# A six-layer transformer stack on one core: layer norms by halves, early table loads, time mixing by feature half, unused products on TensorE

**Trace summary.** How to read it: one execution, slowest core, us unless ns; L and a number is a source line. 1 busy time by engine, 2 the same in 40 slices (tenths; PEclk the granted TensorE clock), 3 DMA queues, 4 the chain that set the end, 5 groups by cost and what they waited for, 6 DMA issues and landing times.

```text
span 1370.4 us, 25414 instructions
## 1 busy us (share of the span) xinstructions
PE 1241.2 (91%) x8951; PEld 650.2 (47%) x8952; DVE 1019.9 (74%) x2279; ACT 909.4 (66%) x1083; POOL 256.5 (19%) x199
## 2 busy tenths in 40 slices
PE   7859989999999999779999649999999999999746
PEld 3536634444444446436666411455554555555323
DVE  3317889999999982269999469788888888871666
ACT  2316756667667666447776182899999889998614
POOL 1212203333310000029998141000000000000000
PEclk9969989999999999989999865899999999999875
DMA  4788896666555401106665856143434444300000
GB/s 145 227 252 271 263 232 152 140 172 158 139 137 118 94 2 65 39 1 191 210 209 192 216 136 133 33 89 70 94 67 92 80 79 90 68 2 24 1 0 16
DMA packets 101260, 160.99 MB, mean 117 GB/s; under 512 B 9072, under 2 KB 57712, under 8 KB 100640
## 3 DMA queue, kind: packets, MB, share of 16 engines
q1 hardware_dynamic: 99664, 158.13, 45.3%
q10 hardware_dynamic: 1488, 1.42, 0.4%
HBM read 114.34 MB, written 45.18 MB: 116 GB/s over the span
## 4 chain that ended last, share of the span: by engine, by line
PE 78%; DVE 8%; issue 6%; ACT 3%; DMA 3%; SPq 2%; POOL 0%; POOLq 0%; DVEq 0%; ACTq 0%
PE PS L559 17%; PE PS L514 17%; PE PS L546 16%; PE PS L282 7%; PE PS L291 6%; PE PS L538 4%; DMA Pz<-in_ctxT 2%; PE PS L945 2%; PE PS L816 1%; ACT Pz L679 1%; SPq L451 1%; PE PS L419 1%; PE PS L876 1%; DVE Pz L602 1%; ACT Pz L681 1%
## 5 line engine op out<-in xcount | busy, mean ns | idle before, releaser
L681 ACT ACTIVATE Pz<-PS 128x1024 f32<-128x1024 f32 x488 | 483.8, 1019 | 144.4 <-PE PS L546 143.9
L602 DVE CUSTOM_DVE_ANT_0 Pz<-PS,Tz 128x512 bf16<-128x512 f32 x512 | 334.8, 689 | 75.9 <-PE PS L514 75.6
L514 PE MATMUL PS<-Kz,Qz 96*128 96x512 bf16 x1024 | 368.9, 401 | 19.7 <-DMA Qz<-q_parts 11.1
L546 PE MATMUL PS<-Qz,Kz 99*128 99x256 bf16 x2048 | 330.1, 275 | 5.8 <-ACT Pz L679 3.0
L599 DVE TENSOR_REDUCE mx<-PS 128x1 f32<-128x512 f32 x448 | 289.6, 687 | 13.8 <-PE PS L514 13.1
L559 PE MATMUL PS<-Pz,Vz 128*17 128x256 f32 x4096 | 271.5, 383 | 0.2 <-ACT Pz L681 0.2
L546 PEld LDWEIGHTS PS<-Qz,Kz 99*128 99x128 bf16 x2048 | 195.1, 98 | 132.4 <-issue 15.0
L514 PEld LDWEIGHTS PS<-Kz,Qz 96*128 96x128 bf16 x1024 | 99.7, 98 | 179.6 <-DVE mx L602 69.3
L559 PEld LDWEIGHTS PS<-Pz,Vz 128*17 128x17 f32 x4096 | 94.2, 96 | 141.3 <-issue 50.1
L685 ACT ACTIVATE PS<-Tz 128x1024 f32<-128x1024 bf16 x120 | 123.4, 1028 | 3.8
L538 PE MATMUL PS<-Tz,identb 128*128 128x512 bf16 x272 | 104.8, 385 | 3.9 <-ACT Pz L681 3.7
(11 more groups left out here) (218 smaller groups left out, 1244.9 us busy)
## 6 DMA issues: line engine op xcount, KB each, us to landing
k_parts<-Pz SPq DMA_DIRECT2D x192, 128.0 KB
Kz<-k_parts SPq DMA_DIRECT2D x64, 384.0 KB, 4.8
v_ones<-Pz SPq DMA_DIRECT2D x32, 544.0 KB, 4.6
Vz<-v_ones SPq DMA_DIRECT2D x64, 272.0 KB, 6.1
Pz<-in_ctxT SPq DMA_DIRECT2D x32, 512.0 KB, 4.2
Kz<-k_parts SPq DMA_DIRECT2D x64, 256.0 KB, 5.6
Kz<-k_parts SPq DMA_DIRECT2D x64, 128.0 KB, 5.9
Pz<-in_mask_pieces SPq DMA_DIRECT2D x16, 512.0 KB, 7.0
```

What stands on the lines that cost most here:

```text
L514: e.matmul(PS[:, unit_bank(L, k, u) if bank is None else bank, :], Qz[0:ROWS, o:o + 128], Kz[b][0:ROWS, hh, c * CH:c * CH + CH], start=Tru ...
L546: m = e.matmul(PS[:, bank, o:o + T], Kz[b][0:KROWS, hh, i * 128:i * 128 + 128], Qz[0:KROWS, q:q + T], start=(L == 0), stop=True, skip_grou ...
L602: e.tensor_tensor_reduce(junk[:, u % 3, :], ps, masks[:, tt, c * CH:c * CH + CH], 1.0, LOWEST, ALU.add, ALU.max, to).then_inc(sem("at_seen ...
L681: m = e.activation(probs(i), PS[:, 2 * (i % 2):2 * (i % 2) + 2, :].rearrange("p a n -> p (a n)"), ACT.Exp)
```

**Timings so far.**

| | before |
|---|---|
| three runs, median (lowest to highest) | 1369.26 us (1368.49 to 1371.78) |
| the profiled execution, its own time | 1372.2 us |
| its span, first to last instruction | 1370.4 us |
| mean granted TensorE clock | 0.931 |
| busy: PE, DVE, ACT, POOL | 91 %, 74 %, 66 %, 19 % |

**Reference program.**

```python
x = x + _L0_xattn_ref(_layernorm(x), ctx, ctx, wq, wk, wv, wo, rel_bias)   # 16 heads of 16, relative bias
x = x + _L0_attn_ref(_layernorm(x), W_in, conv_w, conv_b, W_x, A_log, ...) # selective scan, 512 channels, 16 states
x = x + _L0_ffn_ref(_layernorm(x), W_r, W_k, W_v, mu_r, mu_k)              # sigmoid(xr W_r) * (relu(xk W_k)^2 W_v)
x = x + _L1_xattn_ref(_layernorm(x), ctx, ctx, mask, Wq, bq, ...)          # 16 heads, masked
x = x + _L1_attn_ref(_layernorm(x), time_decay, time_first, ...)           # time mixing, below
x = x + _L1_ffn_ref(_layernorm(x), w_gate, w_up, w_down)                   # products of 8-bit rounded values
```

```python
wkv_t = (e1 * aa + e2 * vt) / (e1 * bb + e2 + 1e-06)
aa = e1b * aa + e2b * vt ;  bb = e1b * bb + e2b
out   = (sigmoid(x @ recep_w) * wkv) @ out_w
```

**Patch.**

- `ln_dve` is split: `ln_half` makes the statistics of two row blocks, and is called for rows 0 and 1 before the sum of rows 2 and 3 is added, then for the others. POOL raises 128x2 twice. DVE waits for the first of the two before blocks 0 and 1 and for the second before 2 and 3. PE transposes row block by row block, both feature halves of each.
- `keep_busy` issues products of the identity with itself (bf16, 128x512) into a PSUM bank that nobody reads: 3, 4 and 8 in `fin`, 5 after each layer norm's transposes but the first, 10 after the `ssm` projection, 17 ahead of the first `mix` product, 14 after its projection, 8 after `tm`'s four products, 32 after its projection, and in `ff` 8 and 12 ahead of the third and fourth block's transposes and 4 behind each of these.
- `table_of` runs a function on one column, whose result nobody reads, ahead of the wait for the first real use; the table is loaded there.
- `tm_dve_exponents` replaces the first half of `tm_dve_decay`: its pieces stand in the two waits of each early part of `fin_dve_part`. ACT's exponentials move from unit `NT - 6` to `NT - 12`. `e1` and `e2` are multiplied by the inverted denominator beforehand, which takes L1268's two operations out of `tm_dve` and puts four of 128x256 into the last attention step.
- `tm_dve` waits for single instructions instead of all: half 0's chain no longer waits for half 1's scans.
- `ff`: rounding, its limits and ACT's subtraction by two halves of the rows; steps whose result is needed late (L1339, L1366) move behind the limits.

```diff
+        def ln_half(e, k, h):
+            rows = (2 * h, 2 * h + 1)
+            for r in rows:
+                mark(e.bn_stats(stats[:, r, :], x[:, r, :]))
+            settle(e)
+            for r in rows:
+                mark(e.bn_aggr(mv[:, r, :], stats[:, r, :]))
+            settle(e)
+            e.tensor_scalar(vare[:, 2 * h:2 * h + 2], mv[:, 2 * h:2 * h + 2, 1], EPS, None, ALU.add)\
+                .then_inc(sem("ln_var"), 1)
...
         def ln_dve(e, k, transposed=True):
             for r in range(RT):
-                mark(e.bn_stats(stats[:, r, :], x[:, r, :]))
-            settle(e)
-            for r in range(RT):
-                mark(e.bn_aggr(mv[:, r, :], stats[:, r, :]))
-            settle(e)
-            e.tensor_scalar(vare[:, :], mv[:, :, 1], EPS, None, ALU.add).then_inc(sem("ln_var"), 1)
-            e.wait_ge(sem("ln_rstd"), k + 1)
-            for r in range(RT):
+                if r % 2 == 0:
+                    e.wait_ge(sem("ln_rstd"), 2 * k + r // 2 + 1)
                 e.tensor_scalar(xn[:, r, :], x[:, r, :], mv[:, r, 0:1], rstd[:, r:r + 1], ALU.subtract, ALU.mult)\
                     .then_inc(sem("ln_norm"), 1)
...
         def ln_pool(e, k):
-            e.wait_ge(sem("ln_var"), k + 1)
-            e.tensor_tensor(rstd[:, :], vare[:, :], nhalf[:, :], ALU.pow).then_inc(sem("ln_rstd"), 1)
+            for h in range(2):
+                e.wait_ge(sem("ln_var"), 2 * k + h + 1)
+                e.tensor_tensor(rstd[:, 2 * h:2 * h + 2], vare[:, 2 * h:2 * h + 2], nhalf[:, 2 * h:2 * h + 2], ALU.pow)\
+                    .then_inc(sem("ln_rstd"), 1)
...
+        def keep_busy(e, n, bank=6):
+            for _ in range(n):
+                e.matmul(PS[:, bank, :].rearrange("p (a n) -> p a n", n=128), identb[:, :],
+                         identb[:, :].unsqueeze(1).broadcast_to([128, 4, 128]), start=True, stop=True,
+                         skip_group_check=True)
...
         def ln_pe(e, k):
-            for c in range(KC):
-                for r in range(RT):
-                    e.wait_ge(sem("ln_norm"), RT * k + r + 1)
+            for r in range(RT):
+                e.wait_ge(sem("ln_norm"), RT * k + r + 1)
+                for c in range(KC):
                     m = e.transpose(PS[:, c, r * 128:r * 128 + 128], xn[:, r, c * 128:c * 128 + 128], identf[:, :])
-                m.then_inc(sem("ln_tps"), 1)
+                    if r == RT - 1:
+                        m.then_inc(sem("ln_tps"), 1)
+            if k:
+                keep_busy(e, 5)
...
-                if i == NT - 6 and L == 1 and k == STEPS - 1:
+                if i == NT - 12 and L == 1 and k == STEPS - 1:
                     tm_act_decay(e)
...
             fin_pe_sums(e, L, 4)
+            keep_busy(e, 3)
             fin_pe_spread(e, L, 4)
+            keep_busy(e, 4)
             for r in range(RT // 2, RT):
                 fin_pe_rows(e, L, NG - 1, r)
+            keep_busy(e, 8)
...
+            if L == 1 and n < KC + 1:
+                tm_dve_exponents(e, 2 * n)
             e.wait_ge(sem("fin_zb"), len(FIN_PARTS) * L + n + 1)
             o = OT[:, g, lo:hi]
...
+            if L == 1 and n < KC + 1:
+                tm_dve_exponents(e, 2 * n + 1)
...
             fin_dve_add(e, L, 0)
             fin_dve_part(e, L, 4)
+            settle(e)
+            ln_half(e, 1 + 3 * L, 0)
             fin_dve_add(e, L, 1)
             settle(e)
+            ln_half(e, 1 + 3 * L, 1)
...
             for rr in range(RT // 2):
                 e.wait_ge(sem("rows_proj"), PROJ[name] + 2 * rr + 2)
                 xx = x[:, 2 * rr:2 * rr + 2, :]
-                mark(e.tensor_tensor(xx, xx, PS[:, 2 + rr, :].rearrange("p (r d) -> p r d", r=2), ALU.add))
-            settle(e)
+                link(e, e.tensor_tensor(xx, xx, PS[:, 2 + rr, :].rearrange("p (r d) -> p r d", r=2), ALU.add))
+                ln_half(e, k, rr)
...
             proj_pe(e, lambda m_, r: yg[:, m_, r * 128:r * 128 + 128], wout, DC, "ssm_yg", 0)
+            e.wait_ge(sem("kv_vcopied"), 8 * NCH + 2)
+            keep_busy(e, 10)
...
+        def table_of(e, f):
+            e.activation(fsc[:, 47:48], onesf[:, 0:1], f)
         def ssm_act(e):
+            table_of(e, ACT.Silu)
...
+            table_of(e, ACT.Exp)
...
+            table_of(e, ACT.Exp)
...
+                to = gated[:, 2 * rr:2 * rr + 2, :]
+                link(e, e.tensor_tensor(to, rg[:, 2 * rr:2 * rr + 2, :], PS[:, 2 + rr, :].rearrange("p (r d) -> p r d", r=2),
+                                        ALU.mult))
+                xx = x[:, 2 * rr:2 * rr + 2, :]
+                link(e, e.tensor_tensor(xx, xx, to, ALU.add))
+                ln_half(e, 3, rr)
...
+            keep_busy(e, 17)
...
+            keep_busy(e, 14)
         def mix_act(e):
+            table_of(e, ACT.Sigmoid)
...
-        def tm_dve_decay(e):
+        def tm_dve_exponents(e, n):
             def step(i_):
                 link(e, i_)
...
+            else:
+                k, c = divmod(n - KC, KC)
...
+            if n == 3 * KC - 1:
+                e.sem_inc(sem("tm_exponents"), 1)
...
+                step(e.tensor_tensor(e1[:, c, :], e1[:, c, :], rden[:, c, :], ALU.mult))
+                step(e.tensor_tensor(e2[:, c, :], e2[:, c, :], rden[:, c, :], ALU.mult))
...
+            keep_busy(e, 8)
             proj_pe(e, lambda m_, r: t1[:, m_, r * 128:r * 128 + 128], wout1, KC, "tm_w", 0)
+            keep_busy(e, 32)
...
+            def scan(c, b):
+                needs(made[c])
+                return did(e.tensor_tensor_scan(aa[:, c, b, 1:AW], e1b[:, c, :], d1[:, c, b * T:b * T + T], 0.0,
+                                                ALU.mult, ALU.add))
...
+            def with_own(c, n):
+                needs(n)
+                return did(e.tensor_tensor(t1[:, c, :], t1[:, c, :], t2[:, c, :], ALU.add))
+            def received(c, n):
+                needs(n)
                 e.wait_ge(sem("tm_rs"), c + 1)
                 e.tensor_tensor(t1[:, c, :], t1[:, c, :], rs[:, c, :], ALU.mult).then_inc(sem("tm_w"), 1)
-            proj_dve(e, "tm")
+            scan(0, 0)
+            n0 = scan(0, 1)
+            scan(1, 0)
+            n0 = weigh(0, n0)
+            n1 = scan(1, 1)
+            n0 = with_own(0, n0)
+            n1 = weigh(1, n1)
+            received(0, n0)
+            n1 = with_own(1, n1)
+            received(1, n1)
+            proj_dve(e, "tm", 5)
...
+            for h in range(2):
+                for r in (2 * h, 2 * h + 1):
+                    mark(e.tensor_scalar(xa[:, r, :], xn[:, r, :], xrs[:, r:r + 1], ROUND, ALU.mult, ALU.add))
+                settle(e)
+                e.tensor_scalar(xa[:, 2 * h:2 * h + 2, :], xa[:, 2 * h:2 * h + 2, :], ROUND + 127.0, ROUND - 128.0,
+                                ALU.min, ALU.max).then_inc(sem("ff_clip"), 1)
+            step(e.tensor_scalar(xiv, xam, 1.0 / 127.0, None, ALU.mult))
...
                 if r >= 1:
-                    e.wait_ge(sem("ff_quant"), r + 1)
+                    e.wait_ge(sem("ff_quant"), r + 2)
                 step(e.tensor_scalar(ha, hf[r], hrs, ROUND, ALU.mult, ALU.add))
                 e.tensor_scalar(ha, ha, ROUND + 127.0, ROUND - 128.0, ALU.min, ALU.max).then_inc(sem("ff_clip"), 1)
+                step(e.tensor_scalar(hiv, ham, 1.0 / 127.0, None, ALU.mult))
+                step(e.tensor_scalar(dsc[:, r:r + 1], hiv, wmean[:, 0:1], None, ALU.mult))
...
-                e.wait_ge(sem("ff_quant"), r + 2)
+                if r == 2:
+                    keep_busy(e, 8, 2)
+                if r == 3:
+                    keep_busy(e, 12, 2)
+                e.wait_ge(sem("ff_quant"), r + 3)
...
+                    keep_busy(e, 4, 2)
                 e.wait_ge(sem("ff_hqT"), r + 1)
...
+            table_of(e, ACT.Silu)
+            for h in range(2):
+                e.wait_ge(sem("ff_clip"), h + 1)
+                e.activation(xq[:, 2 * h:2 * h + 2, :], xa[:, 2 * h:2 * h + 2, :], ACT.Identity, bias=minus_round)\
+                    .then_inc(sem("ff_quant"), 1)
```

78 lines of the change are left out of this document (34 added, 44 removed).

**After the run.** Run time went down by 1.7%.

The changed kernel takes 1346.9 us in the median of four runs (1344.39 to 1350.12), the one before 1369.4; the ratio is 0.983, 95 % interval 0.9813 to 0.9847. The forecast was 1349, its range 1341 to 1359. The profiled execution takes 1346.94 us, its span is 1345.2 (before: 1372.2 and 1370.4, an execution 2.8 above the median), and the mean granted clock is 0.957 instead of 0.931.

What follows compares the result with a forecast made beforehand. Between attentions, chained waits and TensorE's half-clock starts were taken as the bound. Norms 7.9, clock 9.7, time mixing 2.0, `ff` front 0.95, decay 0.45, less 0.9, make 20.1 off 1369.26: 1349 us, range 1341 to 1359.

Steps and rivals of the forecast that it cites:

- Norms: Layer norms by halves: work moves into engine waits and copies wait for fewer transposes; 7.9 us saved over six norms.
- Contention: Layer norms: normalisation beside GpSimd's second power slowed by shared memory interface; 0.3 us per norm, 1.4 in all, not deducted.
- Clock: TensorE between stages: unused products let dense work start at full clock; 10.7 us saved, 9.7 after falls.
- L1407: Gate products, 5.2 us at half clock: 2.5 saved if the clock is kept, 0 if lost; 0.75 taken.
- The queries: Queries' products (L419) ahead of attention 1: 5.24 us to 3.44 at full clock, 1.8 saved.
- such falls: Clock falls between two blocks of unused products: 1.0 us taken off the clock's 10.7.
- `ssm`: First products (L904): half of 2.8 us at half clock saved, 1.4; early tables counted as 0.
- Time mixing and the decay: Order: time mixing by halves ends 2.0 us earlier; decay exponents in VectorE's waits save 0.45, range 0 to 0.9.
- The last stage: `ff`'s end: unused products too long for their gaps, a loss of 0.9 us, range 1.8 loss to 0.9 gain.
- The clock not held: Rival, all blocks: unused products don't hold the clock and only order helps; 1363.5 us, chance 0.12.
- slower by late ends: Rival, every block: unused products run at half clock and end late, 22.3 us against 11.3; 1380 us, chance 0.05.
- a gain lost at attention 1's start: Second rival: transfers or ACT's ones-column fill set attention 1's start, 9.45 us lost; 1358.6 us, chance 0.05.

Runs made afterwards that it cites:

- experiment 1: Changed kernel with no unused products (`keep_busy` issues none), all else kept; ratio 0.9896 against the kernel before, 14.3 us of gain.
- experiment 2: Kernel before with the unused products alone, at the same places and in the same numbers; 1360.7 us, ratio 0.9934.
- experiment 9: Changed kernel with its layer norms whole again instead of by halves, all else kept; 1360.4 us, ratio 0.9925.
- experiment 4: Changed kernel with ACT's four decay exponentials back in unit `NT - 6` of the last attention step; 1350.9 us, ratio 0.9867.
- experiment 7: Changed kernel with the last stage's unused products spread over the gaps of all four row blocks; 1344.1 us, ratio 0.9806.
- experiment 3: Changed kernel without the unused products in the last four row blocks; 1346.9 us, ratio 0.9812.
- experiment 10: Changed kernel with time mixing's operations again for both feature halves at once, factors still divided beforehand; 1351.9 us, ratio 0.9868.
- experiment 5: Changed kernel without early table loads (`table_of` does nothing); 1348.7 us, ratio 0.9847.
- experiment 6: Changed kernel with more unused products where the clock still fell, in `ssm`, behind `mix`, time mixing and `ff`'s input transposes; 1344.2 us, ratio 0.9807.
- experiment 8: Changed kernel with more unused products, the last stage's spread over all its gaps, and decay exponentials over four units; 1339.8 us, ratio 0.9771.

**Why the prediction was right, term by term.**

The two mechanisms of the forecast, shorter work between the stages and a clock held by unused products, are what experiments 1 and 2 show, 14.3 and 9.0 us. The total moved by 22.5 us where 20.1 were forecast. That it came so close is in part luck: in the table some stages gained 8.2 us more than forecast, over half of it in `ssm`, and others 4.6 less. Two of the forecast's small sums are off by under 0.1 us (1.85 for 5.35 less 3.45, and 2.85 for three times 2.1 less 1.18), which moves neither the time nor a chance.

**Norms.** Forecast 7.9; the stages of norms 1, 2 and 4 gained 0.2 to 0.4 more, which fits the power: I took 1.06 for 128x2 as for 128x4, between bounds of 0.53 and 1.06; it takes 0.69 to 0.79, median 0.75 of twelve. Norm 0's gain of 1.08 is carried in full. Experiment 9's total is 13.5 above the change's, and 10.8 of it lies in the norms: behind the longer waits the unused products did not hold the clock in norm 1, so the two parts of my sum are not independent there.

**Contention.** The two normalisations beside POOL's second power take 0.73, and the two behind it 0.74: nothing of L1101's slowing is seen. The Trainium skill, "GPSIMD Engine Reference" (Specifications and Key points), names contention with VectorE instructions in a 2-port mode or with two SBUF inputs, a condition that the prediction left out. Whether a normalisation meets it no run shows. It had no price here, so the sum without it was the right one, and the 1.4 that the range held for it was not needed.

**Clock.** Where I counted on it, it came: L933 and L1194 at 1.00, time mixing and its projection at 1.00. Of L1407 I took the lower part, 0.75, because TensorE idles between the 32 and L1396. The products ran at 1.00 throughout in the changed kernel's trace, and the stage gained 2.15. That is luck too: from the gate products to block 0's transposes the same products took 10.1 us in experiments 4 and 7 but 11.8 in experiment 3 and 12.4, no gain at all, in experiment 10, where the clock was 0.50 from 1312 to 1318.

The queries missed: 1.8 plus 1.1 for norm 3 was forecast, 1.2 measured. In the changed kernel's trace the 14 behind `mix` end 1.81 us before the transposes, the clock falls, the five then take 2.06, end behind the copy (783.19 against 782.02), and L437 runs at 0.78:

```profile
781.13 2.06 PE L413 MATMUL PS<-identb 128*128 128x512 bf16 x5
782.99 4.51 PE L437 MATMUL PS<-xnT,Pz 128*128 128x512 f32 x8
```

In experiment 10, with the same code and the same wait of 1.81, the clock holds:

```profile
781.56 1.24 PE L413 MATMUL PS<-identb 128*128 128x512 bf16 x5
782.64 3.60 PE L437 MATMUL PS<-xnT,Pz 128*128 128x512 f32 x8
```

From the start of the last product of `mix` to attention 1's first product, 26.0 us before, it took 23.1 in experiments 5, 7 and 10, a gain of 2.9 as forecast, and 24.5 to 24.7 in experiments 3 and 4 and with the change. So the terms were right and the clock fell in three of six traces; I had allowed 1.0 for such falls in all. With 21 products (experiments 6 and 8) it took 23.1 both times, which two traces can't tell from chance.

One cost I had left out: the 17 ahead of `mix`'s first product stand behind a wait for four transfers. In experiments 3, 4 and 7 the last of them (`in_bo` in the profile) landed later, TensorE waited 0.85, 1.22 and 1.88 us for it ahead of the 17, and they ended late: in experiment 7 `mix`'s first product starts at 766.50, 1.43 behind its blends (765.07), and norm 2's stage took 17.9 to 18.9 us instead of 17.6.

**`ssm`.** Forecast 1.4, measured 5.7. Two things that I had put at zero. The step width, before (PE, ACT, DVE; then TensorE's window):

```profile
589.83 5.37 PE L911 MATMUL PS<-Kz 128*128 128x512 f32 x8 [3.11 <-ACT Kz L970]
607.88 1.28 ACT L992 ACT_TABLE_LOAD   x1
610.02 3.46 DVE L1086 TENSOR_TENSOR_SCAN Vz<-PS,Vz 128x512 f32<-128x512 f32 x3 [4.98 <-ACT PS L992]
```

```profile
589.80:595.10 5.30, 5.28 (x8) 0.68 0.00 0
```

and with the change:

```profile
584.62 3.67 PE L940 MATMUL PS<-Kz 128*128 128x512 f32 x8 [3.11 <-ACT Kz L1006]
591.54 1.28 ACT L992 ACT_TABLE_LOAD   x1
600.74 3.67 DVE L1124 TENSOR_TENSOR_SCAN Vz<-PS,Vz 128x512 f32<-128x512 f32 x3 [2.59 <-POOL Vz L1065]
```

The first is the table: I looked at the exponential and logarithm of the step width and missed the load at 607.88, on which the first scan waits. Experiment 5 gives 0.7 to 1.0 for it. The second is chance: TensorE waits 3.11 us ahead of L911 and L940 alike, and the clock fell in the one execution and not in the other. With the changed kernel's code here, from these products to L953 it took 11.05 us in its own trace and in experiment 5, and 12.74, as before, in experiments 3, 4, 7 and 10. For the whole stage, experiments 3, 4, 7 and 10 took 181.4, 181.5, 181.5 and 180.2 us, the changed kernel's trace 178.9, the one before 184.6. So of the 5.7, some 2 are luck of that execution.

**Time mixing and the decay.** 2.0 of order: 2.26 measured, split in experiment 10. The end of the attention: 0.95 of clock and 0.45 of decay forecast, 1.2 measured. What I had not seen is that the decay's move makes room for the four multiplications (experiment 4).

**Attention 1.** Forecast unchanged, 1.3 longer. Its last sixteenth lost 1.6 by the clock behind the exponentials' stall (0.54), which falls in some executions at either place. But the whole of attention 1, whose loops nobody changed, took between 476.1 (experiment 5) and 479.8 us (experiment 9), so 1.3 lies within what it varies by.

**The last stage.** Mis-sized, on the loss side as forecast: 1.7 instead of 0.9. The clock fell in the 3 us behind the gate products, so that the eight took 3.40 instead of 1.7; with every gap of the stage filled, experiment 7 has 16.35 for it, 1.55 less than before.

**The rivals.** The clock not held, slower by late ends, or a gain lost at attention 1's start: none came as a whole, though single blocks ended late (0.13 in norm 1, the five of the queries, the eight and twelve in the last stage); the start of attention 1 moved by 14.1 us, more than the 9.45 that the second rival put at stake.

**What to carry to other kernels.**

Filling a TensorE wait with unused products paid where they reached to the end of the wait and not beyond: in the last stage, each gap filled by its own length took 16.35 us, large blocks late in it 19.6, none 17.8. Size them from the trace after the first try, and don't put a block behind a wait for a transfer, where it starts and ends late when the transfer does. Shorten the wait first: halves of a layer norm gave their own time and, in norm 1, also made the filling work. Where the clock can fall by chance, read the stage's time in several traces before a microsecond or two is credited to an edit.

**What the runs showed that I had not expected.**

- The same wait of 3.11 us in front of the same products (`ssm`'s step width) was followed by 0.68 of the clock in one execution and by 1.00 in another. `ssm` with the same code differed by 2.6 us between traces, attention 1 by 3.2 (476.1 in experiment 5, 479.3 with the change), and the totals of the change by 5.7. With every larger gap filled, five runs lay within 2.2 us. In `ssm`, the queries and the gate products the clock goes with the spread; in norm 2 it was a transfer; for attention 1 the cause stays open.
- Some gains came alike in all eight traces with the halves and the unused products: norm 1's stage (9.61 us each time), the first products of `ssm` (17.0) and norm 4's stage (5.01). Those of the step width, the queries and the gate products came in some traces and not in others.
- A power over 128x2 takes 0.75 us against 1.02 over 128x4, so half the columns saved only 0.27.
- Four exponentials of 0.55 us in a row made TensorE wait 1.9 us; one in each of four units made the last sixteenth of the attention shorter by 0.9 (21.18 against 22.06), with the same work.
- What stays open: experiment 9's total is 0.3 us from that of experiment 2, although it holds the time mixing, the tables and `ff`'s front as well, some 4 us by their stages. Its trace has half clock in more stretches (`ssm`'s step width, the last attention step, the gate products). All three also show it in some traces with the halves, so the longer norms are not needed for it; whether they make it more frequent was not tried.
